# Slots written out, and a softmax in place in PSUM, in a clustering and attention kernel

### What does this kernel compute?

```python
def _L0_conv_ref(x, conv1_w, conv1_b, mu, conv2_w, bn...):   # x is group-normalised
    x = einsum('oc,bchw->bohw', conv1_w, x) + conv1_b
    xf = x.reshape(b, c, n);  x_t = xf.transpose(0, 2, 1);  m = mu      # 32 bases
    for _ in range(3):
        z = softmax(matmul(x_t, m), axis=2)                 # over the 32 bases
        z_ = z / (EPS + z.sum(axis=1, keepdims=True))
        m = l2norm(matmul(xf, z_), axis=1)
    rec = relu(matmul(m, z.transpose(0, 2, 1)))
    return batch_norm(einsum('oc,bchw->bohw', conv2_w, rec))

x = x + _L0_conv_ref(_gn(x), ...)
x = x + _L1_conv_ref(_gn(x), ...)     # 1x1 convolutions, theta^T phi, g, residual
```

### What was edited?

All slots of all engines are written out, also 3 to 6. The softmax works on one view of the logits' bank (soft, 128 x 16 x 32) in place: maximum, subtraction, exp, sum, product and the scaled copy to float16 are one instruction each for both images, and the tiles lg, ex and prob are gone. On VectorE the statistics of x1 for its first half (stats_x1(0, 0, 1)) stand between soft_prob and soft_lo of round 1, and the second rec_lo of image b stands behind soft_prob of round 2. On TensorE the gather waits once for the high part of both images.

```diff
@@ slots
-        def slots(eng, slot):
+        def slots(slot):
...
-            with eng.Fori(3, pairs - 1) as t:
+            for t in range(3, pairs - 1):
                 slot(t, em=True, cv=True, lp=True, lq=True, gn=True)
@@ views and tiles
-        lg, ex, prob = (sb(i, [P, PAIR, NT, K]) for i in ("lg", "ex", "prob"))
+        soft = ps[:, 0, :].rearrange("p (t k) -> p t k", k=K)
@@ ScalarE
             def exps(e, r, done):
-                soft = vec_em if r else vec_s0
-                for i in range(PAIR):
-                    act.wait_ge(*soft(e, f"shift{r}{i}"))
-                    nc.scalar.activation(ex[:, i, :, :], lg[:, i, :, :], ACT.Exp,
-                                         scale=1.0 / (S_XN * S_MP)).then_inc(done.sem, 1)
+                act.wait_ge(*(vec_em if r else vec_s0)(e, f"shift{r}"))
+                nc.scalar.activation(soft, soft, ACT.Exp, scale=1.0 / (S_XN * S_MP)).then_inc(done.sem, 1)
             def z_hi(e, r, done):
...
-                for i in range(PAIR):
-                    act.wait_ge(*soft(e, f"prob{r}{i}"))
-                    nc.scalar.activation(zz[:, i, :, 0, :], prob[:, i, :, :], ACT.Copy, scale=S_Z).then_inc(done.sem, 1)
+                act.wait_ge(*(vec_em if r else vec_s0)(e, f"prob{r}"))
+                nc.scalar.activation(zz[:, :, :, 0, :].rearrange("p i t k -> p (i t) k"), soft, ACT.Copy,
+                                     scale=S_Z).then_inc(done.sem, 1)
@@ VectorE
+            def per_token(a):
+                return a[:, :, :].rearrange("p i t -> p (i t)").unsqueeze(2).to_broadcast([P, PAIR * NT, K])
             def soft_shift(e, r):
...
-                for i in range(PAIR):
-                    nc.vector.tensor_tensor(lg[:, i, :, :], logits[:, i, :, :],
-                                            lmax[:, i, :].unsqueeze(2).to_broadcast([P, NT, K]),
-                                            ALU.subtract).then_inc(v.sem, 1)
+                nc.vector.tensor_tensor(soft, soft, per_token(lmax), ALU.subtract).then_inc(v.sem, 1)
             def soft_prob(e, r):
-                for i in range(PAIR):
-                    dve.wait_ge(*a(e, f"exp{r}{i}"))
-                    nc.vector.tensor_reduce(esum[:, i, :], ex[:, i, :, :], AX_X, ALU.add).then_inc(v.sem, 1)
+                dve.wait_ge(*a(e, f"exp{r}"))
+                nc.vector.tensor_reduce(esum[:, :, :].rearrange("p i t -> p (i t)"), soft, AX_X, ALU.add).then_inc(v.sem, 1)
...
-                for i in range(PAIR):
-                    nc.vector.tensor_tensor(prob[:, i, :, :], ex[:, i, :, :],
-                                            erec[:, i, :].unsqueeze(2).to_broadcast([P, NT, K]),
-                                            ALU.mult).then_inc(v.sem, 1)
+                nc.vector.tensor_tensor(soft, soft, per_token(erec), ALU.mult).then_inc(v.sem, 1)
             def soft_lo(e, r):
-                for i in range(PAIR):
-                    dve.wait_ge(*a(e, f"zhi{r}{i}"))
-                    nc.vector.scalar_tensor_tensor(zz[:, i, :, 1, :], prob[:, i, :, :], S_Z, zz[:, i, :, 0, :],
-                                                   ALU.mult, ALU.subtract).then_inc(v.sem, 1)
+                dve.wait_ge(*a(e, f"zhi{r}"))
+                z_hi, z_lo = (zz[:, :, :, q, :].rearrange("p i t k -> p (i t) k") for q in range(2))
+                nc.vector.scalar_tensor_tensor(z_lo, soft, S_Z, z_hi, ALU.mult, ALU.subtract).then_inc(v.sem, 1)
@@ VectorE, order in a slot
                 if em:
                     soft_prob(t, 1)
+                if cv:
+                    dve.wait_ge(*vec_x1(a, "x1_2"))
+                    stats_x1(0, 0, 1)
                 if em:
                     soft_lo(t, 1)
...
                 if lp:
                     pg_lo(p, 1)
-                if cv:
-                    dve.wait_ge(*vec_x1(a, "x1_2"))
-                    stats_x1(0, 0, 1)
...
                 if cv:
                     rec_lo(b, 0)
+                if em:
+                    soft_prob(t, 2)
+                if cv:
                     rec_lo(b, 1)
-                if em:
-                    soft_prob(t, 2)
@@ TensorE, gather
                 for i in range(PAIR):
                     if r == 0:
                         pe.wait_ge(xtl_turned[i], (e + 1) * 16)
-                    pe.wait_ge(*hi(e, f"zhi{r}{i}"))
+                    if i == 0:
+                        pe.wait_ge(*hi(e, f"zhi{r}"))
...
-                for i in range(PAIR):
-                    pe.wait_ge(*soft(e, f"zlo{r}{i}"))
+                pe.wait_ge(*soft(e, f"zlo{r}"))
```

More of the change, by code:

```diff
@@ L232, in soft_names @@
         def soft_names(r):
-            return [f"max{r}", f"shift{r}0", f"shift{r}1", f"sum{r}0", f"sum{r}1", f"erec{r}", f"prob{r}0", f"prob{r}1",
-                    f"zlo{r}0", f"zlo{r}1"]
+            return [f"max{r}", f"shift{r}", f"sum{r}", f"erec{r}", f"prob{r}", f"zlo{r}"]
         def base_names(r):
@@ L245, in build @@
         vec_s0 = steps("vec_s0", soft0)
-        act_s0 = steps("act_s0", ["exp00", "exp01", "zhi00", "zhi01"])
+        act_s0 = steps("act_s0", ["exp0", "zhi0"])
         pe_s0 = steps("pe_s0", ["logits0"])
@@ L249, in build @@
                        + soft_names(2) + ["zdup"] + base_names(2) + ["mdup"])
-        act_em = steps("act_em", ["ln0", "rsq0", "exp10", "exp11", "zhi10", "zhi11", "ln1", "rsq1",
-                                  "exp20", "exp21", "zhi20", "zhi21", "zt0", "zt1", "ln2", "rsq2", "mt"])
+        act_em = steps("act_em", ["ln0", "rsq0", "exp1", "zhi1", "ln1", "rsq1", "exp2", "zhi2", "zt0", "zt1", "ln2", "rsq2", "mt"])
         pe_em = steps("pe_em", ["mass0", "v0", "u0", "n20", "mp0", "logits1", "mass1", "v1", "u1", "n21", "mp1", "logits2",
@@ L436, in slot @@
                     root_x1(b)
-            slots(pool, slot)
+            slots(slot)
         @block.scalar
@@ L683, in slot @@
                     norm_x1(b, 1, 0)
-            slots(act, slot)
+            slots(slot)
         @block.vector
@@ L883, in soft_shift @@
                 dve.wait_ge(*(pe_em if r else pe_s0)(e, f"logits{r}"))
-                nc.vector.tensor_reduce(lmax[:, :, :].rearrange("p i t -> p (i t)"),
-                                        logits.rearrange("p i t k -> p (i t) k"), AX_X, ALU.max).then_inc(v.sem, 1)
+                nc.vector.tensor_reduce(lmax[:, :, :].rearrange("p i t -> p (i t)"), soft, AX_X, ALU.max).then_inc(v.sem, 1)
                 dve.wait_ge(*v(e, f"max{r}"))
-                for i in range(PAIR):
-                    nc.vector.tensor_tensor(lg[:, i, :, :], logits[:, i, :, :],
-                                            lmax[:, i, :].unsqueeze(2).to_broadcast([P, NT, K]),
-                                            ALU.subtract).then_inc(v.sem, 1)
+                nc.vector.tensor_tensor(soft, soft, per_token(lmax), ALU.subtract).then_inc(v.sem, 1)
@@ L892, in soft_prob @@
             def soft_prob(e, r):
                 v, a = (vec_em, act_em) if r else (vec_s0, act_s0)
-                for i in range(PAIR):
-                    dve.wait_ge(*a(e, f"exp{r}{i}"))
-                    nc.vector.tensor_reduce(esum[:, i, :], ex[:, i, :, :], AX_X, ALU.add).then_inc(v.sem, 1)
-                dve.wait_ge(*v(e, f"sum{r}1"))
+                dve.wait_ge(*a(e, f"exp{r}"))
+                nc.vector.tensor_reduce(esum[:, :, :].rearrange("p i t -> p (i t)"), soft, AX_X, ALU.add).then_inc(v.sem, 1)
@@ L898, in soft_prob @@
+                dve.wait_ge(*v(e, f"sum{r}"))
                 nc.vector.reciprocal(erec[:, :, :], esum[:, :, :]).then_inc(v.sem, 1)
                 dve.wait_ge(*v(e, f"erec{r}"))
-                for i in range(PAIR):
-                    nc.vector.tensor_tensor(prob[:, i, :, :], ex[:, i, :, :],
-                                            erec[:, i, :].unsqueeze(2).to_broadcast([P, NT, K]),
-                                            ALU.mult).then_inc(v.sem, 1)
+                nc.vector.tensor_tensor(soft, soft, per_token(erec), ALU.mult).then_inc(v.sem, 1)
@@ L1147, in slot @@
                     rec_lo(b, 0)
-                    rec_lo(b, 1)
                 if em:
                     soft_prob(t, 2)
+                if cv:
+                    rec_lo(b, 1)
                 if em:
@@ L1159, in slot @@
                 if em:
-                    dve.wait_ge(*vec_em(t, "zlo21"))
+                    dve.wait_ge(*vec_em(t, "zlo2"))
                     zp = zz[:, :, :, :, :].rearrange("p i t q k -> p (i t) (q k)")
@@ L1228, in slot @@
                     map_sum(a, 0)
-            slots(dve, slot)
+            slots(slot)
         @block.tensor
@@ L1644, in slot @@
                     apply_theta(a, vec_gn2(b, "grp"))
-            slots(pe, slot)
+            slots(slot)
 def pack_weights(inputs, np):
```

### What did one profiled run look like?

How to read it: one execution, slowest core, us unless ns; L and a number is a source line. 1 busy time by engine, 2 the same in 40 slices (tenths; PEclk the granted TensorE clock), 3 DMA queues, 4 the chain that set the end, 5 groups by cost and what they waited for, 6 DMA issues and landing times. The chain is left out here.

```text
span 701.8 us, 19101 instructions
## 1 busy us (share of the span) xinstructions
PE 558.9 (80%) x7434; PEld 378.6 (54%) x7434; DVE 543.7 (77%) x1489; ACT 381.2 (54%) x612; POOL 158.9 (23%) x99
## 2 busy tenths in 40 slices
PE   0255557788988898878988699876988999889886
PEld 0145445555765665545665466654665667445543
DVE  5667678968899888976898588985899789867632
ACT  4416526753875387635775178643876343555342
POOL 1500400340224021602043020520234020320220
PEclk9985578888999999997999699997999999999999
DMA  6750470390039204930079002860058004111022
GB/s 249 108 193 2 82 220 2 92 270 1 2 126 225 104 2 150 184 154 3 2 206 276 5 2 81 175 228 4 3 160 173 32 2 152 61 61 61 6 84 91
DMA packets 80258, 70.74 MB, mean 101 GB/s; under 512 B 67616, under 2 KB 67616, under 8 KB 80032
## 3 DMA queue, kind: packets, MB, share of 16 engines
q1 hardware_dynamic: 80160, 69.39, 35.2%
HBM read 35.83 MB, written 16.78 MB: 75 GB/s over the span
## 5 line engine op out<-in xcount | busy, mean ns | idle before, releaser
L412 POOL TENSOR_TENSOR x_l<-x,x_h 128x1024 f16<-128x1024 f32 x32 | 68.9, 2154 | 110.7 <-ACT x_h L543 109.4
L430 POOL TENSOR_TENSOR x_l<-xs,x_h 128x1024 f16<-128x1024 f32 (+1 forms) x32 | 69.6, 2189 | 89.6 <-ACT x_h L530 89.6
L1011 DVE SCALAR_TENSOR_TENSOR pg_l<-ps,pg_h 128x512 f16<-128x512 f32 x64 | 43.7, 684 | 37.3 <-ACT pg_h L483 37.2
L535 ACT ACTIVATE x<-x,gshift,gscale 128x1024 f32<-128x1024 f32 x32 | 39.5, 1234 | 57.3 <-DVE gshift L869 57.3
L483 ACT ACTIVATE pg_h<-ps 128x512 f16<-128x512 f32 x64 | 38.0, 594 | 53.9 <-PE ps L1245 52.7
L1239 PE MATMUL ps<-wpg_h,x_h 128*128 128x256 f16 x256 | 63.3, 285 | 0.0
L1239 PE MATMUL ps<-wpg_l,x_h 128*128 128x256 f16 x256 | 62.8, 283 | 0.0
L1288 PE MATMUL ps<-zz,xt_l 128*128 128x32 f16 x768 | 24.8, 182 | 43.8 <-ACT zz L468 25.8
L1239 PE MATMUL ps<-x_h,a_h 128*128 128x512 f16 x128 | 50.1, 392 | 6.4 <-DVE a_h L1034 5.9
L493 ACT ACTIVATE ob<-ps,bias 128x512 f32<-128x512 f32 x32 | 21.9, 683 | 58.5 <-PE ps L1245 56.1
L1239 PE MATMUL ps<-rec_h,w2t_h 128*128 128x512 f16 x128 | 50.8, 397 | 1.1 <-DVE x L1003 0.6
(11 more groups left out here) (229 smaller groups left out, 1557.8 us busy)
## 6 DMA issues: line engine op xcount, KB each, us to landing
image<-x_dram SPq DMA_DIRECT2D x16, 1024.0 KB, 7.0
xres<-x_dram SPq DMA_DIRECT2D x16, 1024.0 KB, 7.4
out_dram<-pack SPq DMA_DIRECT2D x16, 512.0 KB, 6.4
out_dram<-ob SPq DMA_DIRECT2D x16, 512.0 KB, 3.1
pack<-pack_dram SPq DMA_DIRECT2D x1, 1280.0 KB, 11.5
pack<-pack_dram SPq DMA_DIRECT2D x1, 939.0 KB, 4.6
xt_h<-x_h SPq DMA_TRANSPOSE x16, 4.5
xt_l<-x_l SPq DMA_TRANSPOSE x16, 5.2
```

The lines of the kernel that those rows point to most:

```text
L412: nc.gpsimd.tensor_tensor(x1l[:, i, ct, :], x1[:, i, ct, :], x1h[:, i, ct, :], ALU.subtract).then_inc(pool_gn2.sem, 1)
L430: nc.gpsimd.tensor_tensor(xl[:, k, 0:n], xs[:, k, 0:n], xh[:, k, 0:n], ALU.subtract).then_inc(pool_gn1.sem, 1)
L535: nc.scalar.activation(x1[:, i, ct, :], x1[:, i, ct, :], ACT.Identity, bias=gshift2[:, ct:ct + 1], scale=gscale2[:, ct:ct + 1]).then_inc(a ...
L1011: nc.vector.scalar_tensor_tensor(pl[:, 2 * j:2 * j + 2, :].rearrange("p t c -> p (t c)"), ps[:, 4 + j % 2, :], S_PHI / (S_XN * S_W), ph[:, ...
```

### How long did it take before?

| | |
|---|---|
| median of 3 runs | 698.26 us |
| the profiled execution: its time, span | 703.65 us, 701.8 us |
| TensorE busy | 558.9 us (80%) |
| VectorE busy | 543.7 us (77%) |
| ScalarE, GpSimd busy | 381.2 us (54%), 158.9 us (23%) |
| mean granted TensorE clock | 0.905 |
| 180 to 263 us: TensorE, VectorE busy, clock | 75.36, 73.87, 0.98 |
| 346 to 429 us: TensorE, VectorE busy, clock | 71.57, 65.50, 0.88 |
| 512 to 590 us (78 us): TensorE, VectorE busy, clock | 72.09, 69.25, 0.96 |

### What did the forecast say?

The prediction took TensorE and VectorE to share the bound in full slots, with the clustering rounds' chain running through both. From 698 us it took 19 for the jumps and 2 for the softmax: 677 us, between 667 and 689.

### What happened to the run time?

Change in run time: -4.2%.

The kernel after takes 669.97 us (median of 4 runs, 668.1 to 671.44), and the kernel before beside it 698.47 us: a ratio of 0.958, interval 0.954 to 0.962, or 29 us less. The profiled execution took 671.44 us, with a span of 669.5 us and a mean granted clock of 0.944, from 0.905.

The account below looks back on a forecast made before the run.

Parts of the forecast that it names:

- The jumps back: At the loop's three jumps back: idle time goes when slots are written out, 16.5 us, or 19 with the lower clock.
- The softmax: Softmax steps of the 24 rounds: fewer VectorE passes against lost overlap between the images, about -2 us in all.
- plus 0.5 and minus 0.6 a round: Softmax, each round: 0.5 us added by lost overlap between the images, 0.6 us saved by fewer VectorE passes.
- The lost overlap: TensorE's gather of the first image waits for whole exp, z and VectorE passes: plus 0.5 us a round.
- The saving of 0.6 a round by fewer passes: VectorE's softmax: one 0.69 us pass replaces two of 0.79; about 0.9 us less busy, 0.6 counted a round.
- The moved statistics and rec_lo: Instructions moved in the new order: they fill gaps, and nothing was counted for them.
- The way in which it was to end slower: Fused steps stretch 24 rounds by 1 us each, only 16.5 us returns: 706 us; slower by over 1% had chance 0.03.

### Why was the prediction right on the whole, and where it failed?

The forecast was 677 us, between 667 and 689; the kernel takes 669.97, so it lies in the range, on the fast side. Of the 29 us, 17 are those of the slots written out, which take away the stall at each jump back of the loop; the other 12.5 are those of the softmax and the order, mainly because VectorE's instructions in the last of the three rounds no longer stall behind GpSimd's subtractions. The first part was forecast at 19 us, the second at 2.

**The jumps back.** The step was that 5.5 to 6.4 us of idle time stand at each of three jumps, that no engine's result is what TensorE lacks there, and that 19 us come back. The cause was right and shown: with the loop kept on TensorE alone the kernel takes 704.05 us beside 697.89 of the kernel before, and at one of its jumps the gather begins 3.5 us late and breaks off for another 2.1. The Trainium skill, "Runtime: NRT & Kernel Launch", section "Instruction fetch mechanics", says that a taken branch out of the current window of instructions stalls until its target is fetched. The trace agrees as far as a stall stands behind each jump; that it is a fetch, no run here shows.

The size was right by luck. With the slots written out and nothing else the kernel took 684.73 us, ratio 0.976 (0.971 to 0.981), that is 17 us. In the kernel before, from VectorE's copy of the bases m to the next reciprocal of the column sums, a jump adds 5.0, 6.9 and 5.6 us over the 12.8 without one, and the way on to the maximum of the next round, at a clock that had fallen, another 5.2 us in all: 22.7 us. TensorE, busy for 2.2 to 2.7 of the 6 us before VectorE reads these column sums, had a granted clock of 0.52, 0.50 and 0.50 there, its lower level of 1.2 GHz, and of 0.78, 0.78 and 0.85 in the ten us behind; written out, the same ten us had 0.90, 1.00 and 0.96. Some 8 us were lost again, which the forecast did not have: written out, the float16 copy of zz in the last round starts just behind a subtraction on GpSimd and takes 2.40 us instead of 0.42, in four slots more.

**Other engines' jumps.** The forecast has no term for them. None is needed while TensorE jumps too, but with TensorE alone written out (684.48 us), VectorE's first instruction of a slot came 2.3 us late with nothing to wait for.

**The softmax.** This is the step that failed: "plus 0.5 and minus 0.6 a round", about -2 us in all. From the kernel with the slots written out (0.976) to the kernel after (0.958) the ratio falls by 0.018, which is 12.5 us. What was misread is the product's mean of 0.79 us for 128x256, taken as the cost of every pass. It was two kinds of run in one mean: most pairs took 0.76 us, and those of the last round 2.62, since the first of them started 0.12 us behind a GpSimd subtraction of 2.12 us that reads SBUF, and ended only after it. Its siblings of the same size, at 0.42 us, should have raised the question.

**The main cause of these 12.5 us** is that VectorE's instructions in the last round no longer run into GpSimd's subtractions, which make the low part of the normalised x. In a full slot the products went from 2.62 to 0.70 us, the copy of zz from 2.40 to 0.42 and the ratio of the masses from 1.28 to 0.51, together 4.7 us in each of five slots. With the new kernel's softmax tiles put back into SBUF it took 684.45 us, the gain all gone: the low part of z, with both inputs in SBUF, took 1.72 us instead of 0.69, and the copy behind it 1.55 instead of 0.42. With these subtractions cut to an eighth, the old softmax took 649.49 us and the new one 661.27: the sign turned round.

The Trainium skill, "SBUF — State Buffer", section "Who interferes with whom", says that a VectorE instruction with two SBUF inputs contends with a GpSimd instruction that reads SBUF, and that one with at most one SBUF input, outside the two-port modes, does not. The trace agrees: 1.72 us with prob in SBUF, 0.69 with it in PSUM, both within such a subtraction. For VectorE's two-port modes the same section has whichever starts first block the other; the copy of zz agrees, 0.42 us where it started 0.16 us ahead of GpSimd, 2.40 where it started 0.02 behind.

**The lost overlap** between the images was put at 0.5 us a round. With short subtractions, where the gain from GpSimd is nearly out of the sum, the new softmax and its order cost 12 us, or 0.5 a round. That the two figures meet is luck: of the 12.7 us that TensorE waits longer, 8.0 are for the rec_lo that the new order puts behind the product, and 4.7, or 0.2 a round, for z. The order and the one instruction a step were not taken apart there, and an in-place softmax that goes image by image was not run, so the size of the lost overlap alone stays open. The saving of 0.6 a round by fewer passes does not show: one pass of 0.70 stands against a pair of 0.76.

**The moved statistics and rec_lo** were counted as nothing, and that failed too. With them put back the kernel took 677.96 us, ratio 0.968 against 0.958, or 7 us more. They move the copy of zz ahead of GpSimd's second subtraction of the slot: 0.42 us on average, 1.51 with the old order. The gaps that they fill count for less: from the product of the middle round to that of the last are 20.2 us with the new order and 20.6 with the old one, and from there to the next product, over the copy, 20.3 and 22.0.

The way in which it was to end slower, with 1 us a round that nothing hides, did not come: even with GpSimd's subtractions short, softmax and order together cost half that.

### What carries over to other kernels?

Before a mean duration is taken as a cost, compare it with siblings of the same size, and look in the timeline at what GpSimd does while the long ones run: here a mean of 0.79 us an instruction hid pairs of 0.76 and 2.62. Where VectorE and GpSimd work at once, a VectorE operand in PSUM, or a start some tenths of a us earlier, can be worth more than the instruction's own length (1.72 against 0.69 us, 2.40 against 0.42); and any change that shifts the phase can undo it, so measure a change alone and in company. A hardware loop with bodies of some 80 us cost at each jump back, on TensorE and, hidden behind it, on VectorE; write out the engine whose wait says "issue", then look which engine's jump comes to light.

### What did the runs show of the hardware that was not expected?

- A jump back stalled TensorE in two parts, 2.8 to 3.5 us ahead of the gather and 1.8 to 2.4 us after its 26th matmul, and VectorE by 2.2 to 2.3 us where TensorE had no jump.
- A 128x1024 float16 copy within SBUF on VectorE took 0.42 us, or 2.40 us where a GpSimd subtraction had begun 0.02 us earlier. Short ones stall as well: ratio, 128x64, took 0.20 us free and 1.28 us beside GpSimd.
- A VectorE instruction that read one input from PSUM and one from SBUF kept its 0.69 us within a GpSimd subtraction.
